# One row region per expert for both token halves in an attention and mixture-of-experts kernel

**Trace summary.** One profiled execution on the slowest core, in us unless ns is written; L12 is line 12 of the kernel. 1 busy time (PEld: TensorE's weight loads), 2 busy tenths in 40 slices (PEclk: granted clock), 3 DMA queues, 4 the chain that ended last, 5 costly groups with the idle time before them and its releaser, 6 DMA issues.

```text
span 1775.6 us, 32358 instructions
## 1 busy us (share of the span) xinstructions
PE 1752.3 (99%) x8486; PEld 805.6 (45%) x8486; DVE 1160.7 (65%) x3137; ACT 746.4 (42%) x1438; POOL 252.2 (14%) x285
## 2 busy tenths in 40 slices
PE   8999999999999999999999999999999999999997
PEld 3444444444444444444444444444444444444553
DVE  6988766666666666666666766666666666454442
ACT  4666454443444444444444344333333334223332
POOL 3000000000000000000010000000000000145565
PEclk9999999999999999999999999999999999999998
DMA  7888656667676676676666677777777878999997
GB/s 251 227 234 245 188 134 149 167 160 164 166 170 160 163 166 161 160 163 163 158 156 150 172 179 183 172 181 182 171 173 171 178 176 205 235 298 259 200 174 99
DMA packets 513106, 322.42 MB, mean 182 GB/s; under 512 B 400273, under 2 KB 416657, under 8 KB 513042
## 3 DMA queue, kind: packets, MB, share of 16 engines
q1 hardware_dynamic: 475442, 258.16, 60.6%
q0 software_dynamic: 16864, 38.35, 10.8%
q10 hardware_dynamic: 20736, 25.18, 4.9%
HBM read 151.10 MB, written 76.37 MB: 128 GB/s over the span
## 4 chain that ended last, share of the span: by engine, by line
PE 95%; DMA 2%; DVE 1%; issue 1%; ACT 1%; SPq 0%; POOLq 0%; DVEq 0%; ACTq 0%; POOL 0%
PE ps L1632 19%; PE ps L1634 19%; PE ps L1633 19%; PE ps L1738 12%; PE ps L1739 12%; PE ps L1740 12%; PE ps L1812 1%; DMA out<-val_region,tok_ids 1%; PE ps L1651 0%; PE ps L1652 0%; PE ps L1653 0%; PE ps L1748 0%; DMA work<-work 0%; DVE work L1246 0%; DMA slots<-work,slots_u 0%
## 5 line engine op out<-in xcount | busy, mean ns | idle before, releaser
L1632 PE MATMUL ps<-key_region,work 128*128 128x512 f16 (+1 forms) x1268 | 480.6, 379 | 0.3 <-DMA work<-q_scratch 0.3
L1633 PE MATMUL ps<-key_region,work 128*128 128x512 f16 (+1 forms) x1268 | 480.6, 379 | 0.0
L1634 PE MATMUL ps<-key_region,work 128*128 128x512 f16 (+1 forms) x1268 | 480.6, 379 | 0.0
L916 ACT ACTIVATE work<-work 128x512 f32<-128x512 f32 x256 | 161.3, 630 | 564.8 <-DVE work L1246 564.4
L1738 PE MATMUL ps<-val_region,work 128*128 128x512 f16 x1024 | 387.8, 379 | 3.3 <-DVE work L1288 1.9
L1740 PE MATMUL ps<-val_region,work 128*128 128x512 f16 x1024 | 388.0, 379 | 0.0
L1739 PE MATMUL ps<-val_region,work 128*128 128x512 f16 x1024 | 387.9, 379 | 0.0
L1246 DVE SCALAR_TENSOR_TENSOR work<-ps,r_cur,work 128x512 f32<-128x512 f32 x256 | 191.8, 749 | 148.4 <-PE ps L1634 135.1
L1268 DVE TENSOR_TENSOR work<-work 128x512 f16<-128x512 f32 x256 | 176.4, 690 | 71.9 <-ACT work L929 71.8
L1256 DVE CUSTOM_DVE_ANT_0 work<-work 128x512 f32<-128x512 f32 x256 | 177.3, 693 | 49.1 <-DVE work L1253 49.1
L924 ACT ACTIVATE work<-work,exp_bias 128x512 f32<-128x512 f32 x256 | 181.4, 709 | 63.3 <-DVE exp_bias L1264 56.9
(11 more groups left out here) (212 smaller groups left out, 1588.9 us busy)
## 6 DMA issues: line engine op xcount, KB each, us to landing
work<-in_adj SPq DMA_DIRECT2D x256, 256.0 KB, 2.9
turned_rows<-work SPq DMA_DIRECT2D x33, 256.0 KB
work<-in_valueT SPq DMA_DIRECT2D x8, 1024.0 KB, 5.9
work<-in_keyT SPq DMA_DIRECT2D x8, 1024.0 KB, 5.6
q_scratch<-work SPq DMA_DIRECT2D x8, 1024.0 KB, 5.2
work<-q_scratch SPq DMA_DIRECT2D x32, 256.0 KB, 2.7
work<-in_x SPq DMA_DIRECT2D x32, 256.0 KB, 3.1
work<-in_WeT ACTq DMA_DIRECT2D x64, 128.0 KB
```

The costliest lines, as they stand in the source:

```text
L916: nc.scalar.activation(w[:, c * CW:(c + 1) * CW], s_adj[:, c % 2, :], ACT.Abs).then_inc(abs_done, 1)
L1632: nc.tensor.matmul(bank, st[0], mv[0], start=(k == 0), stop=False)
L1633: nc.tensor.matmul(bank, st[0], mv[1], start=False, stop=False)
L1634: last = nc.tensor.matmul(bank, st[1], mv[0], start=False, stop=(k == n - 1))
```

**Timings so far.**

- median of 3 runs: 1779.45 us (1778.86 to 1780.74)
- the profiled execution: 1777.42 us, span 1775.6 us
- TensorE busy (PE): 1752.3 us, 99% of the span
- VectorE (DVE) / ScalarE (ACT) / GpSimd (POOL) busy: 65% / 42% / 14%
- chain that ended last: PE 95%, DMA 2%, DVE 1%, issue 1%, ACT 1%
- granted TensorE clock, mean: 0.997 of full speed

**Reference program.**

```python
xn = layernorm(x)
q = xn @ Wq.T + bq;  k = key @ Wk.T + bk;  v = value @ Wv.T + bv
s = (q @ k.T) / 64 * adj
prob = softmax(where(abs(s) < 1e-5, -1e9, s))
x = x + (prob @ v) @ Wm.T + bm

xn = layernorm(x)
gate = softmax(xn @ Wg + bg)                 # 8 experts
vals, idx = top_k(gate, 2)                   # normalised to sum 1
out = x + sum over the two: vals * (xn @ We[idx].T + be[idx])
```

**Modification.** There is one set of regions for all tokens, so a region holds an expert's rows of the first half and behind them those of the second. The sequence has 71 blocks instead of 78. The first 25 hold rows of the first half alone; the next 14 may hold rows of either half and are stored twice, once to each output, with the row numbers that do not belong to it out of bounds and skipped; the last 32 are of the second half. Each row carries its token's number in either half. Experts are taken in an order in which those with a full block of the first half come first, worked out on VectorE in tiles 18 to 20. All rows are stored as two half-precision parts, and TensorE turns the last 46 blocks by eight half-precision products with an identity instead of four float32 transposes. 24 blocks are turned by a DMA ahead of time in tiles 21 to 28, instead of 33 in tiles 20 to 30. All accumulating stores have a bound. The diff is cut to its core.

```diff
-    REGION = TH + 1
+    REGION = T + 1
     DUMMY = E * REGION
-    BLOCKS = (2 * NH + E * (P - 1)) // P
-    SEQ = HALVES * BLOCKS
-    LEAD, PAIRS = 33, 6
-    AT_ONCE = 3
-    WEIGHTS_AT = (0, 3, 6, 9)
-    OF_HALF = [0] * LEAD + [1] * LEAD + [0, 1] * PAIRS
+    FULL = -(-(2 * NH - E * (P - 1)) // P)
+    MIXED = (2 * NH + E * (P - 1)) // P - FULL
+    SEQ = (2 * N + E * (P - 1)) // P
+    BLOCKS = SEQ - FULL
+    AT_ONCE, TURN_FROM, TURN_TILES = 3, TH + 5, 8
+    WEIGHTS_AT = (0, 3, 5, 6)
     AHEAD = 2
...
-                self.first, self.h = first, OF_HALF[first]
-                self.at = OF_HALF[:first].count(self.h) + self.h * BLOCKS
-                self.i1 = OF_HALF[:first].count(1)
+                self.first, self.h = first, int(first >= FULL)
+                self.mixed = FULL <= first < FULL + MIXED
+                self.i1 = max(0, first - FULL)
...
-        lead, rest = steps[:LEAD], steps[LEAD:]
+        lead, rest = steps[:FULL], steps[FULL:]
...
+            def add_mixed(st):
+
+                pool.wait_ge(y_scaled, st.count())
+                settle()
+                if st.i1:
+                    pool.wait_ge(mixed_added, 16 * st.i1)
+                    settle()
+                else:
+                    for back in range(1, BEHIND + 1):
+                        pool.wait_ge(y_added[(st.first - back) % RING], st.added(back))
+                        settle()
+                nc.gpsimd.indirect_dma_start(
+                    out=outs[0], out_offset=bass.IndirectOffsetOnAxis(ap=tok_first_id(st.b16), axis=0),
+                    in_=y_out[:, st.b8, :], in_offset=None, bounds_check=NH - 1, oob_is_err=False,
+                    compute_op=ALU.add).then_inc(mixed_added, 16)
+                if st.i1:
+                    pool.wait_ge(y_added[(st.first - 1) % RING], st.added(1))
+                    settle()
+                nc.gpsimd.indirect_dma_start(
+                    out=outs[1], out_offset=bass.IndirectOffsetOnAxis(ap=tok_id(st.b16), axis=0),
+                    in_=y_out[:, st.b8, :], in_offset=None, bounds_check=NH - 1, oob_is_err=False,
+                    compute_op=ALU.add).then_inc(y_added[st.b8], 16)
...
             def add_block(st):
 
+                if st.mixed:
+                    add_mixed(st)
+                    return
                 pool.wait_ge(y_scaled, st.count())
                 settle()
                 if any(st.beside(back) for back in range(1, BEHIND)):
-                    k = st.at - st.h * BLOCKS
+                    k = st.i1 if st.h else st.first
                     overlap = pool.value_load(overlaps[k:k + 1, st.h:st.h + 1], min_val=0, max_val=16)
                 behind = next((back for back in range(BEHIND, 2 * BEHIND) if st.beside(back)), None)
                 if behind:
                     pool.wait_ge(y_added[(st.first - behind) % RING], st.added(behind))
                     settle()
                 for back in range(1, BEHIND):
-                    if st.beside(back):
+                    if st.beside(back) and steps[st.first - back].mixed:
+                        pool.wait_ge(y_added[(st.first - back) % RING], st.added(back))
+                        settle()
+                    elif st.beside(back):
                         pool.wait_ge(y_added[(st.first - back) % RING], overlap + (st.added(back) - 16))
                         settle()
                 nc.gpsimd.indirect_dma_start(
                     out=outs[st.h], out_offset=bass.IndirectOffsetOnAxis(ap=tok_id(st.b16), axis=0),
-                    in_=y_out[:, st.b8, :], in_offset=None, compute_op=ALU.add).then_inc(y_added[st.b8], 16)
+                    in_=y_out[:, st.b8, :], in_offset=None, bounds_check=NH - 1, oob_is_err=False,
+                    compute_op=ALU.add).then_inc(y_added[st.b8], 16)
...
-                if st.first in (3, 4):
-                    scatter_row(T - 2, 1, int(st.first == 4))
-                if st.first in (6, 7):
-                    scatter_row(T - 1, 1, int(st.first == 7))
+                if st.first in (3, 6):
+                    scatter_row(T - 2, int(st.first == 6))
+                if st.first in (8, 11):
+                    scatter_row(T - 1, int(st.first == 11))
...
             def load_expert(e):
 
                 act.wait_ge(s_mm, (T - 1) * C + e + 1)
+                if e == 0:
+                    act.wait_ge(tables_done, 1)
+                expert = act.value_load(order[0:1, e:e + 1], min_val=0, max_val=E - 1)
                 for a in range(2):
-                    nc.scalar.dma_start(we_parts[:, 2 * e + a], we_dram[2 * e + a]).then_inc(we_loaded[e], 16)
+                    nc.scalar.dma_start(we_parts[:, 2 * e + a], we_dram[expert * 2 + a]).then_inc(we_loaded[e], 16)
...
+                halves = tok_in[st.b16][:, 0:D].bitcast(F16)
                 for k in range(KC):
-                    last = nc.tensor.transpose(tokT_bank(st.t2)[:, k * P:(k + 1) * P],
-                                               tok_in[st.b16][:, k * P:(k + 1) * P], ident[:, :])
+                    turned = tokT_bank(st.t2)[:, k * P:(k + 1) * P]
+                    nc.tensor.matmul(turned, halves[:, k * P:(k + 1) * P], ident_half[:, :], start=True, stop=False)
+                    last = nc.tensor.matmul(turned, halves[:, D + k * P:D + (k + 1) * P], ident_half[:, :],
+                                            start=False, stop=True)
                 last.then_inc(tokT_mm, 1)
```

More of the change, by code:

```diff
@@ L69, in graph_attention_moe_kernel @@
     GATE_STEPS, PICK_STEPS, SLOT_STEPS = 9, 2, 5
-    TABLE_STEPS = 25
-    TURNED = AT_ONCE * (T - 1 - (TH + 4))
-    assert TURNED <= BLOCKS and TOKS % RING == 0 and len(OF_HALF) == SEQ and LEAD + PAIRS == BLOCKS and (T % HALVES) == 0
+    TURNED = AT_ONCE * TURN_TILES
+    assert TURNED <= FULL <= BLOCKS and TOKS == RING and HALVES == 2 and T % HALVES == 0 and TURN_FROM + TURN_TILES < T - 1
     PIECES = 4
@@ L165, in graph_attention_moe_kernel @@
         we_halves = q1_words[:, WP:2 * WP].bitcast(F16).rearrange("p (h o) -> p h o", h=2)
-        behind = q1_words[0:1, 0:BLOCKS * E].rearrange("p (b e) -> p b e", b=BLOCKS)
-        k_real = q1_words[0:1, BLOCKS * E:BLOCKS * E + BLOCKS]
-        is_spare = q1_words[0:1, BLOCKS * E + BLOCKS:BLOCKS * E + 2 * BLOCKS]
+        first_behind, first_part = (q1_words[0:1, i * FULL * E:(i + 1) * FULL * E].rearrange("p (b e) -> p b e", b=FULL)
+                                    for i in range(2))
+        is_at = q1_words[0:1, 2 * FULL * E:2 * FULL * E + E * E].rearrange("p (r e) -> p r e", r=E)
         later = q1_words[:, 0:P]
-        passed = q1_words[:, P:P + 2 * E].rearrange("p (i e) -> p i e", i=2)
-        assert BLOCKS * (E + 2) <= KC * P
+        passed = q1_words[:, P:P + 4 * E].rearrange("p (i e) -> p i e", i=2)
+        ranks_at = 2 * FULL * E + E * E
+        has, rank_with, rank_without, order_f = (q1_words[0:1, ranks_at + i * E:ranks_at + (i + 1) * E] for i in (0, 1, 2, 0))
+        has_sum = [q1_words[0:1, ranks_at + 3 * E + i * 12:ranks_at + 3 * E + (i + 1) * 12] for i in range(2)]
+        assert ranks_at + 3 * E + 24 <= KC * P and E == 8
+        rest_at, rest_words = 12288 + ROW_AT, BLOCKS * 2 * E
+        rest_behind, rest_part = (work[0:1, rest_at + i * rest_words:rest_at + (i + 1) * rest_words].rearrange(
+            "p (b e) -> p b e", b=BLOCKS) for i in range(2))
+        assert rest_at + 2 * rest_words <= 12288 + 4 * CW
         taken[0] = 0
@@ L247, in graph_attention_moe_kernel @@
         blocks_u = sb("blocks_u", [P, E], U32)
-        blocks_f = [sb(f"blocks_f{i}", [P, E + E // 2], F32) for i in range(2)]
-        region_gap = sb("region_gap", [P, E], F32)
-        nd = sb("nd", [P, 1], F32)
+        full_u = sb("full_u", [P, E], U32)
+        blocks_f = [sb(f"blocks_f{i}", [P, 3 * E], F32) for i in range(2)]
+        full = sb("full", [P, E], F32)
+        begun = sb("begun", [P, E], F32)
+        used = sb("used", [P, E], F32)
+        starts = sb("starts", [P, 2 * E + 1], F32)
+        gaps = sb("gaps", [P, 2 * E], F32)
+        rank_row = sb("rank_row", [1, 2 * E + 1], F32)
+        rank_gap = sb("rank_gap", [1, 2 * E], F32)
+        order = sb("order", [1, E], U32)
         iota_k = sb("iota_k", [1, BLOCKS], F32)
@@ L282, in graph_attention_moe_kernel @@
         q_dram = nc.dram_tensor("q_scratch", (T, P, 2 * KC * P), F16, kind="Internal").ap()
-        slots = [nc.dram_tensor(f"slots{h}", ((DUMMY + 1) * P, ROW), F32, kind="Internal").ap() for h in range(HALVES)]
+        slots = nc.dram_tensor("slots", ((DUMMY + 1) * P, ROW), F32, kind="Internal").ap()
         x_tiles = x.rearrange("(t p) d -> t p d", p=P)
@@ L396, in graph_attention_moe_kernel @@
         rows_kept = sem("rows_kept")
-        padded = [sem(f"padded{h}") for h in range(HALVES)]
+        padded = sem("padded")
+        mixed_added = sem("mixed_added")
         tok_loaded = [sem(f"tok_loaded{b}") for b in range(TOKS)]
@@ L431, in loads @@
             def loads(self):
```

(158 more changed lines are left out.)

201 lines of the change are left out of this document (87 added, 114 removed).

**Estimate beforehand.** After attention TensorE was taken to set the pace until the accumulating stores take over at the end; 18.1 us of products off and 3.1 us of turning added left 15.0 us saved, counted as 13: 1766 us, range 1756 to 1783 us.

**Outcome.** Run time went up by 1.0%.

The changed kernel takes 1798.51 us (median of 4 runs, 1796.85 to 1799.01), the kernel before 1779.15 us: a ratio of 1.0101, interval 1.0084 to 1.0119, or 19 us more. The profiled execution took 1798.05 us.

The account below looks back on a forecast made before the run.

Parts of the forecast that it names:

- The product sum: TensorE after attention: 7 blocks less save 18.1 us, 7 more turned add 3.1 us, leaving 15.0 us saved.
- eight half-precision products costing what four float32 transposes did: Turning a block on TensorE: eight products of 128 columns take 0.43 us, what the four transposes took.
- the store path and TensorE start level: From the first mixed block, 135 us of stores against TensorE's 139 us, so the product time removed should mostly show.
- 135 us of stores: From the first mixed block: fourteen blocks at 5.25 us plus 61 us for the 32 unmixed blocks.
- 139 us of TensorE: From the first mixed block: 46 blocks at 3.03 us each on TensorE.
- the rate of the stores in the mixed stage: Accumulating stores to the outputs: about 5.25 us a mixed block while TensorE needs 3.03 us.
- The landing: A store's landing, taken from the chain as 4.99 us; each store waits for the one before on its output.
- the next start: From one store's landing to the following store's start on its output, taken from the chain as 0.26 us.
- The 1.9 us: Unmixed blocks' time per store, from 21 GpSimd stores counted in the 40 us from 1700 to 1740.
- strongest way to a slower end: Paired, bounded stores land in 7 us each: 163 us of stores, ending near 1788 us; slower overall given 17%.

**Why the prediction was wrong.**

The forecast was 13 us faster; the changed kernel is 19 us slower.

**The product sum was right.** The forecast took 7 blocks of 2.59 us off TensorE and added 7 turns of a block's rows (features onto partitions), 15 us less in all, with eight half-precision products costing what four float32 transposes did. In the changed kernel undisturbed blocks of the second stage are 3.03 to 3.04 us apart, as before, and with the mixed blocks' stores taken away the last 46 blocks took 138.8 us where 139 were forecast.

**The step that failed first: that the saving would show because the store path and TensorE start level.** The forecast compared 135 us of stores with 139 us of TensorE, both from the first mixed block on (one that may hold rows of either half and is stored to both outputs), and took the start of that block from the products ahead of it. It did not ask when that block's rows are there. They need the rows of the last two tiles scattered into the regions, the tables built and eight padding writes landed, and are loaded from 1613.9 us on, in the kernel before from 1618.0. Before, 31 products of the first half ran ahead of the first turn, which came at 1624.33 us; now 23 do. So the first stage had been the cover for that work, and the change takes 8 of its 33 blocks away. Block 24 ended at 1627.2 us, 18.3 us later than before. 3 us of it were there at the first block, behind the longer wait at the end of attention; 2.7 us of waiting for late biases and 3.6 us for the rows are seen as TensorE's waits, and after three of its idle stretches it ran at half clock. One of them is the wait of 2.13 us that ended at 1597.72 us. Two windows behind it (stretch, length, busy us of PE, PEld, DVE, ACT and POOL, granted clock, DMA share, GB/s):

```profile
1599.00:1602.00 3.00, 3.00 (x8) 1.06 (x7) 1.63 (x7) 1.64 (x3) 1.55 (x1) 0.50 1.19 166
1603.00:1606.00 3.00, 3.00 (x16) 1.37 (x14) 0.81 (x3) 0.82 (x2) 1.51 (x2) 1.00 1.09 301
```

It reads: 8 matmuls in 3 us at a clock of 0.50, which is 1.2 GHz, and 16 at 1.00, 2.4 GHz; the starts are 0.43 us apart in the first window and 0.22 us in the second. The Trainium skill, "TensorE: Matmul & The Clock Gate" (Part 1), says that a gate passes only a share of the clock's pulses depending on how busy TensorE has lately been; the trace agrees, as the clock fell to 0.50 behind the idle stretches.

The price of this late start was measured twice, in kernels without paired stores. The kernel before, with 25 blocks of the first half ahead instead of 33 (and so 14 alternating pairs of blocks at its end instead of 6), got about 9 us slower (1788.88 against 1778.63 us, ratio 1.0051, 1.0032 to 1.0071). And the changed kernel without the mixed blocks' stores gained 4 us on the kernel before (1774.44 us, ratio 0.9975, 0.9961 to 0.9989), not 15: 11 us are lost, by the medians. In its trace TensorE is 16.6 us late at block 24 (1625.5 against 1608.9 us) and wins 15.5 us behind it (46 blocks in 138.8 us, before 53 in 154.3), and the end follows the last bias by 9.9 us instead of 12.4. So the loss lies ahead of the mixed blocks' products, and most of the forecast saving went there.

**The second step that failed: the rate of the stores in the mixed stage.** The forecast said 5.25 us for a mixed block and 1.9 us for the others, 135 us in all. Measured were 5.95 and 2.12 us, and the first mixed store began 9.7 us after the scaling of its block did, since it waits for three stores of the first stage to land, whose median landing is 8.2 us. From 1640.59 to the last store at 1789.58 us are 149 us.

The landing was as forecast, 4.8 us in the median against 4.99; the next start came 0.72 us behind it and not 0.26, and the two chains of stores, taking turns, need 5.95 us a block where a single one needs 5.42. The 1.9 us was a misreading: two stretches of 20 us count 21 store instructions of the kernel before, but one of them began ahead of the first stretch and one that crosses 1720 us is counted in both. GpSimd's timeline of the kernel before has 19 starts in these 40 us, 2.1 us each, the first, the last of the first stretch and the last of all being:

```profile
1700.50 1.54 POOL L827 DMA_INDIRECT out<-val_region,tok_ids  x1 [0.35 <-issue]
...
1719.03 1.54 POOL L827 DMA_INDIRECT out<-val_region,tok_ids  x1 [0.31 <-issue]
...
1739.95 1.54 POOL L827 DMA_INDIRECT out<-val_region,tok_ids  x1 [0.47 <-ACT val_region L1052]
```

With 2.1 the forecast's own sum gives 14 x 5.25 + 32 x 2.1 = 141 us of stores, no longer less than TensorE's 139. The forecast's strongest way to a slower end, that the paired stores land in 7 us each, named the right path but not what happened on it, since they landed in 4.8 us.

**The main cause.** The ordered stores of the 14 mixed blocks, which go to both outputs, cost 24 us: with them the changed kernel takes 1798.5 us, without them 1774.4 us (by the ratios to the kernel before, 1.0101 and 0.9975, 22 us). In the traces of these two, TensorE takes 151.4 us for the 46 blocks behind block 24 with the mixed stores and 138.8 us without, and the end follows the last bias by 17.5 us instead of 9.9. With only one store a mixed block, still in strict order, the kernel takes 1789.1 us, so 9 us come with the second store and the larger part, 15 us, remains with the first (7 and 15 by the ratios). That the order makes this part is read from the trace: the single stores start 5.42 us apart, one landing of 4.8 us after another, while the stores behind the mixed blocks of the changed kernel, in looser order, start 2.12 us apart.

Thus -15 us of products, +11 us of late start and +24 us of ordered stores make +20 us; measured +19. The sum is an account and no further proof, as the 11 us is what the kernel without the mixed stores leaves of the 15; the independent figure for the late start is the 9 us of the kernel before. Whether the two costs simply add is not shown: in the full changed kernel, with only the padding moved to ScalarE, TensorE was 7 us further on and the time did not change, as the stores began no sooner.

**Why the order stands.** Two mixed blocks of one output may hold the same token, so each store waits for the one before. The Trainium skill, "DMA: Bandwidth & Descriptors" (Rules for kernel authors), says that an accumulating DMA reads its destination and writes it later, that another write landing in between is lost, and that one has to wait for the earlier DMA's semaphore. The kernel before waits so where its rows may be the same tokens, the changed one at every mixed store; no run here shows the loss, and none had mixed stores without their order.

What stays open is how the late start divides between the wait at the end of attention, VectorE's table, the padding and the half clock. Issuing the padding from ScalarE brought the rows 5 us sooner and the time nothing (1799.0 us), because ScalarE itself was held up by it.

**What to carry to other kernels.**

Before counting the time of work that is to be taken away, look at what runs beside it: products that cover a chain of table, padding and load are worth keeping until that chain is short. When a store is to wait for the one before it, reckon a block as one landing plus the next start, here 5.4 us, against the 3.0 us of the engine that feeds it; rings of 16 buffers for row numbers and results put the stop off (TensorE first waited 24 blocks behind the first mixed one) but not away. Where two paths come out level in a sum, give each its own start time before trusting the margin.

**What the runs showed of the hardware.**

In these traces an accumulating store is no quicker, in the median, when part of its rows is out of bounds. A row of a mixed block is within bounds for one output at most, and yet both of its stores land in 4.8 us in the median, the unmixed stores behind them in 4.9 us (2.7 to 6.5). The landing is longer where the DMA engines are busier: in the first stage, with a DMA share of 1.04, the stores took 8.2 us (4.8 to 10.1), in the mixed stage 4.8 us at a share of 0.62. The share alone does not set it, as the kernel before has 6.2 us at 1.09 (1640 to 1720 us). The Trainium skill, "DMA: Bandwidth & Descriptors" (Latency and other measured facts), says that the fixed cost of a DMA is mostly the receipt's round trip to the memory it writes, HBM being the slowest, and smaller at a lighter HBM load; the direction agrees, though the runs do not separate the load from other causes.

Eight direct transfers of 257.5 KB, each to an address loaded just before it, kept ScalarE for 8.35 us (SyncE 9.52 us for the same eight), which is time that its activations wait. The issue itself takes only 0.34 us of the 1 us for each (median); the loading of the address takes 0.31 us, and register instructions and short gaps make up the rest.
